# Perceiver block on one core: on VectorE the normalisation of a key tile is put ahead of the split of the tile before it

**Trace summary.** One profiled execution on the slowest core, in us unless ns is written; L12 is line 12 of the kernel. 1 busy time (PEld: TensorE's weight loads), 2 busy tenths in 40 slices (PEclk: granted clock), 3 DMA queues, 4 the chain that ended last, 5 costly groups with the idle time before them and its releaser, 6 DMA issues. The chain is left out here.

```text
span 3058.2 us, 68097 instructions
## 1 busy us (share of the span) xinstructions
PE 2822.3 (92%) x27732; PEld 2328.6 (76%) x27732; DVE 1519.5 (50%) x2287; ACT 1465.5 (48%) x1334; POOL 874.5 (29%) x616
## 2 busy tenths in 40 slices
PE   5889899989899989999899999898999999999999
PEld 4666667766677767776677767674899998999998
DVE  5444444444444444444444444445748846658755
ACT  1444444444444444444444444443645646646554
POOL 3434343434343444434343434341000000000000
PEclk7999999999999999999999999999999999999999
DMA  4223222232222222322222232321454455555553
GB/s 186 77 73 79 75 75 79 72 82 72 79 73 77 73 79 72 82 72 79 75 74 80 72 82 72 79 72 56 152 187 175 175 196 197 191 192 188 179 192 131
DMA packets 194488, 334.58 MB, mean 109 GB/s; under 512 B 21736, under 2 KB 122344, under 8 KB 173040
## 3 DMA queue, kind: packets, MB, share of 16 engines
q1 hardware_dynamic: 194416, 333.56, 34.9%
HBM read 281.57 MB, written 51.90 MB: 109 GB/s over the span
## 5 line engine op out<-in xcount | busy, mean ns | idle before, releaser
L561 ACT ACTIVATE probs<-s_ps 128x3072 f32<-128x3072 f32 x260 | 711.2, 2735 | 752.9 <-PE s_ps L1247 539.3
L485 POOL TENSOR_TENSOR ctx_lo<-ctx_raw,ctx_hi 128x512 fp32r<-128x512 f32 x196 | 251.5, 1284 | 1174.2 <-DVE ctx_hi L789 1162.0
L495 POOL TENSOR_TENSOR k_var<-k_var,neg_half 128x16 f32<-128x16 f32 x196 | 571.1, 2914 | 15.3
L799 DVE CAST kt_hi<-k_rows 128x512 fp32r<-128x512 f32 x196 | 84.1, 429 | 895.3 <-DMA k_rows<-k_dram 895.3
L1206 PE MATMUL kv_ps<-wk_hi,ctx_hi 128*128 128x496 f32 x784 | 340.7, 435 | 140.8 <-DVE o_sum L834 113.8
L749 DVE TENSOR_TENSOR w_lo<-w_raw,w_hi 128x2048 fp32r<-128x2048 f32 x160 | 367.8, 2299 | 174.5 <-ACT w_hi L603 174.3
L1550 PE MATMUL f_ps<-h_hi,w_hi 128*128 128x256 f32 x1536 | 428.4, 279 | 0.0
L1550 PE MATMUL f_ps<-h_hi,w_lo 128*128 128x256 f32 x1536 | 427.5, 278 | 0.0
L1550 PE MATMUL f_ps<-h_lo,w_hi 128*128 128x256 f32 x1536 | 427.5, 278 | 0.0
L1258 PE MATMUL kv_ps<-probs,v_sb 128*32 128x256 f32 x6272 | 355.7, 382 | 40.2 <-issue 20.5
L603 ACT ACTIVATE w_hi<-w_raw 128x2048 fp32r<-128x2048 f32 x160 | 306.2, 1914 | 76.0 <-PE y_ps L1534 61.9
(11 more groups left out here) (211 smaller groups left out, 4684.8 us busy)
## 6 DMA issues: line engine op xcount, KB each, us to landing
w_raw<-w_dram SPq DMA_DIRECT2D x160, 1024.0 KB, 4.8
ctx_raw<-ctx_dram SPq DMA_DIRECT2D x196, 256.0 KB, 2.7
k_dram<-k_blocks SPq DMA_DIRECT2D x784, 64.0 KB, 1.7
k_rows<-k_dram SPq DMA_DIRECT2D x196, 256.0 KB, 2.9
qkv_w<-qkv_w_dram SPq DMA_DIRECT2D x1, 3072.0 KB, 13.6
bias_rows<-bias_rows_dram SPq DMA_DIRECT2D x1, 1280.0 KB, 14.5
wq<-wq_dram SPq DMA_DIRECT2D x1, 1024.0 KB, 5.6
wk_rows<-wk_dram SPq DMA_DIRECT2D x1, 1024.0 KB, 7.6
```

Of the source, the lines that this page charges most:

```text
L485: g.tensor_tensor(ctx_lo[r % 2][:], raw[r % 3][:], ctx_hi[r % 2][:].bitcast(f32), ALU.subtract).then_inc(ctx_lo_made, 1)
L495: g.tensor_tensor(k_var[:, 2], k_var[:, 1], neg_half[:].to_broadcast([P, H]), ALU.pow)\
L561: s.activation(probs[run][:], s_ps[:], ACT.Sigmoid).then_inc(probs_made, 1)
L799: v.tensor_copy(hi, rows_).then_inc(kt_hi_made, 1)
```

**Timings so far.**

| | before |
|---|---|
| median of 3 runs | 3076.77 us (3074.22 to 3082.68) |
| profiled execution, its time | 3059.96 us |
| its span | 3058.2 us |
| mean granted TensorE clock | 0.975 of full |
| TensorE matmuls busy | 2822.3 us (92%) |
| VectorE busy | 1519.5 us (50%) |
| ScalarE busy | 1465.5 us (48%) |
| GpSimd busy | 874.5 us (29%) |

**Computes.**

```python
qh = _layernorm((q @ Wq.T) per head, gq, bq) * scale      # 256 rows, 16 heads of width 32
kh = _layernorm((k @ Wk.T) per head, gk, bk)              # 25088 rows
vh = (v @ Wv.T) per head
attn = sigmoid(einsum('bhqd,bhkd->bhqk', qh, kh))         # sigmoid, no softmax
x = einsum('bhqk,bhkd->bhqd', attn, vh)                   # summed over 25088 keys
return x @ Wp.T + bp
```

**Modification.** In `step`, the two instructions of `normalise(it, r)` are written ahead of the two of `split_keys(it, r - 1)`. Nothing else differs: not the work, the buffers, the waits that each instruction carries, nor any other engine's program.

```diff
                 high_part(it, r + 1)
                 sum_squares(it, r)
                 copy_values(it, r)
+                normalise(it, r)
                 if split:
                     split_keys(it, r - 1)
-                normalise(it, r)
```

**Estimate beforehand.** Bound: a closed chain through VectorE, GpSimd's power and DRAM, three round trips a unit. 64 x (31.04 - 27.8) = 207 us, plus 2 for start and end, gives 3076.8 - 209 = 2868 us; likely range 2835 to 2908, wider range to 2925.

**Effect.** Change in run time: -7.5%.

The changed kernel ran in 2846.15 us (median of 4 runs, 2845.06 to 2852.68) against 3079.72 us for the kernel before (4 runs, 3074.22 to 3083.85). The ratio is 0.9247, 95% interval 0.9225 to 0.9269: 7.5% faster. A second measurement gave 0.9242 (0.9220 to 0.9263). The profiled executions stand at 3059.96 and 2852.68 us, 207 us apart.

A forecast was written before the change was run, and what follows sets the result against it.

The forecast's parts named there:

- one closed chain: Loop through VectorE, GpSimd's power and DRAM, said to set the attention's pace: three round trips end to end, 31.35 us.
- the legs: Stretches of one attention unit between transposes and splits: 6.17, 7.61, 6.32, 2.48, 6.28 and 2.49 us, sum 31.35.
- the leg through the power: From transpose of a' to that of b', waiting for GpSimd alone: 6.35 us, beside a 6.32 us round trip.
- New chain: The attention loop after the change: 6.17, 7.61, 6.35 and 7.61 us, sum 27.74, two round trips; 27.8 taken.
- TensorE's floor: TensorE's attention work with no wait at full clock: 27.54 us a unit, 2853 us, or 2836 without the offset.
- The moved wait: On VectorE, scaling waits for GpSimd's power with the split behind it; costed at nothing, covered by TensorE's output matmuls.
- the clock rival: TensorE's clock goes on falling in half of the attention units: 28.6 us a unit, 2921 us; chance 0.10.
- A longer round trip: DRAM trips of key tiles lengthen to 7.0 us each: 29.2 us a unit, 2959 us; chance 0.10.
- Nothing moves: In the attention, the output sum's wait is given back elsewhere as TensorE is filled to 91%: 3077 us; chance 0.03.
- Slower: Longer GpSimd passes hold splits back: 9.26 us each restores 31.04 us a unit; 2.0 us longer gives 3122; chance 0.03.
- the offset of 17 us: Median of the runs above the profiled execution, carried along: 2868 us forecast for the median against 2851.

The follow-up runs named there:

- e4: Kernel before, with one more 128-byte DRAM to DRAM transfer waited for between write and read back of every key tile: 3487.52 us, ratio 1.1382.
- e6: Kernel before, with GpSimd's power taken on 8 of the 16 heads only, the others scaled by one: 2988.10 us, ratio 0.9745.
- e3: Kernel before, old order, with the output sum put between the split of tile b and the normalisation of tile c: 3154.53 us, ratio 1.0295.
- e1: Kernel before, with normalisation ahead of split in the step of tile c alone: 2911.05 us, ratio 0.9500.
- e2: Kernel before, with normalisation ahead of split in the step of tile b alone: 2916.44 us, ratio 0.9517.
- e5: Changed kernel, with one more 128-byte DRAM to DRAM transfer waited for in every key tile's round trip: 3105.74 us, ratio to the kernel before 1.0139.
- e12: Changed kernel, with GpSimd's low part for the next unit's first tile behind tile c's power and held until tile c's scaling is done: 2822.81 us, ratio 0.9178.
- e9: Changed kernel with GpSimd's power on 8 of 16 heads, run again beside the changed kernel: 2823.74 us, ratio to the kernel before 0.9177.
- e7: Changed kernel, with GpSimd's power taken on 8 of the 16 heads only: 2828.41 us, ratio to the kernel before 0.9225.
- e10: Changed kernel, with GpSimd's low part for the next unit's first tile behind tile c's power, not ahead of it: 2871.70 us, ratio 0.9326.

**Why the prediction was right, and where it was off.**

- **The bound.** That VectorE's queue, GpSimd and the trip through DRAM form one closed chain, with three trips end to end, was the ground of everything. e4 shows the three (3.1 trips of growth), e6 the one pass through GpSimd, e3 that TensorE's largest wait was a symptom. That the legs add up to the unit's length is no evidence by itself, since legs laid end to end over one unit always do; what counts is that each starts as the one before it ends, without slack, and that the doses of e4 and e6 came through nearly in full (3.1 trips, 77 of 81 us).
- **The move.** One trip fewer for each of the two steps if done alone (e1, e2), two left in the full change (e5). Either step alone takes out about 2.2 us a unit; both together 3.3, not 4.4. In numbers of DRAM waits VectorE went from three over two to one, while the chain kept two trips: the second, that of tile a, has no wait on VectorE any more, since it lies beside the leg through the power, 6.32 against 6.35 us. e5, with longer trips, brings its wait back (126 waits, two a unit).
- **New chain.** Forecast 27.74 us, measured 27.47 in the unit shown and 27.65 on average in the middle of the loop; its last leg was 7.41 rather than 7.61. With start and end the 64 units average 27.74. I had taken 27.8. That this average equals the forecast of the chain is luck: it holds first and last units of 28.7 to 30.7 us, and the legs were read from a unit of 31.35 us, which is 0.31 longer than the mean from which the gain was then counted. Taken off the mean unit, the legs' gain of 3.61 us would leave 27.43. What came was a gain of 3.30 us a unit. That TensorE's own work, right beside it, held back the rest is likely and was not tested by itself.
- **TensorE's floor.** It was put at 27.54 us a unit, 2853 us for the kernel, and the median came out below that. Where TensorE alone set the pace, units took 27.35 us (e12) and 27.37 (e9).
- **The moved wait.** Costed at nothing. TensorE waited twice for `kt_lo` in the whole attention, 1.8 us in sum; in the kernel before it had been three times, 4.8 us. The cover was TensorE's output matmuls, as said.
- **The clock.** It stayed at 1.00 in the stretch, so the clock rival fell. The prediction set a unit with the lower clock behind a 1.81 us wait against one at full clock with waits of 0.59 and 0.84. That reading was wrong: the second unit begins behind such a wait too.

```profile
1055.29 0.46 PE L1206 MATMUL kv_ps<-wk_hi,ctx_hi 128*128 128x496 f32 x1 [1.82 <-DVE o_sum L834]
```

Nearly every unit of the kernel before has this wait, and only 29 of 64 have the lower clock, so its length does not decide. The waits of 1.8 us are gone and so is the lower clock; which rule links them is open. The clock did not make the gain: before, the 29 units with lower clock took 31.05 us on average and the 35 without it 31.03.
- **The rivals.** A longer round trip did not come (6.19 us in the unit shown; the median landing of the read back went from 2.9 to 3.0 us). "Nothing moves" would need TensorE's 91% to be its own doing, and it was not. "Slower" needed passes through GpSimd of 9.26 us; they took 7.52 and 7.41.
- **The size.** Between profiled executions I forecast 209 us and 207 came, closer than the terms deserve: 211 us in the 64 units, 2 ahead of them, and 6 lost behind them, in work that the change does not touch (that stretch takes 975 to 991 us in the profiles). Between medians it was 233, so 2846 came where I had said 2868. The term that was mis-sized is the offset of 17 us that I carried along from the profiled execution to the median: in the kernel before, the profiled execution was faster than the other runs by that much, in the changed one it was slower than them by 6. The cause is open. The kernel before hangs on 192 trips, where 0.1 us on each is 19 us, which would do it; no run shows that it did. Its runs spread from 3058 to 3084 us in all, and its medians in the later measurements were 3062.6, 3065.5, 3072.9 and 3076.4 us, so one execution at 3060 is nothing special. The ratios, 0.9247 and 0.9242, are steadier than the times.
- **What I did not see** is that the bound after the change is the chain and not TensorE, by some 0.3 us a unit (e9, e12). The sum had both so near that nothing in the prediction hung on it, but in e7 I took the wrong one.

**What to carry to other kernels.**

When an engine waits much and yet no engine is full, follow one steady unit from a transpose, a store or a sum back to itself; if every leg starts as the one before it ends, with no slack between, only what shortens that loop counts, and the longest wait in the list need not be in it. In an in-order queue, put the instruction that starts a long trip ahead of the one that waits for such a trip, if its own inputs are ready. Once two loops are near each other, test each with a small dose (a shorter or longer leg) before deciding which one to work on.

**What the runs showed of the hardware.**

VectorE's scaling, an operation with two inputs in SBUF, took 1.70 us beside a GpSimd subtraction of 1.28 us and 0.67 apart from it (e10, e12). The two lay side by side for 1.16 us, and 1.02 of them were lost to VectorE. The Trainium skill ("GPSIMD Engine Reference", Specifications) says that GpSimd and VectorE share SBUF interfaces, with contention when the VectorE instruction has two SBUF inputs or runs in a two-port mode; this trace agrees for two inputs. In e12 the copy that makes `kt_hi`, with a single input in SBUF, took 1.12 us beside the same GpSimd work, in 60 of 196 cases, and 0.38 to 0.47 in all but two of the others; the transpose ahead of it lay beside that work for 0.5 us and kept its 0.71 us. GpSimd's power took 2.91 us on 16 columns and 1.64 on 8.

TensorE's granted clock fell to its lower level in 29 of the 64 units of the kernel before, mostly in 5 to 8 units in a row, although the wait at the start of the unit was about 1.8 us in nearly all of them. In the changed kernel, where that wait is at most 0.5 us, all but one of the 64 units stayed at full clock.
